# Maxima 27 steps ahead, first maxima by key halves, token rows on ScalarE's queue

## The chip, the cores and the metric

The kernel runs on all eight cores of one Trainium2 chip, the same program on each, one launch. A core has five engines that run their own instruction streams and meet at semaphores: TensorE (PE, with its weight loads shown as PEld), VectorE (DVE), ScalarE (ACT), GpSimd (POOL) and SyncE (SP), which here only issues DMAs. ScalarE and GpSimd can issue DMAs too. The metric is the device time of one execution in microseconds, which is that of the slowest core. Lower is better.

## The reference, cut to what matters

The input is 4 sequences of 2048 tokens with 256 features. The first layer halves the features: the first 128 go through multi-head attention as they are, and through a second attention after Holt smoothing along the sequence. A feed-forward block and a mixture of experts follow.

```python
def mha(xin, wq, bq, wk, bk, wv, bv, wo, bo):          # H = 8 heads of 16
    q, k, v = ...                                      # xin @ w.T + b, by heads
    scores = einsum('bshd,bthd->bhst', q, k) / sqrt(16)
    a = softmax(scores, axis=-1)
    return einsum('bhst,bthd->bshd', a, v).reshape(b, s, 128) @ wo.T + bo

def holt(x, alpha=0.1, beta=0.1):                      # along the sequence
    level, trend = x[:, 0], 0
    nl = alpha * xt + (1 - alpha) * (level + trend)    # at each step t
    nt = beta * (nl - level) + (1 - beta) * trend

x1 = layernorm(xh + mha(xh, ...1), g1, be1)            # branch 0, xh = x[:, :, :128]
x2 = layernorm(xsh + mha(xsh, ...2), g2, be2)          # branch 1, xsh = holt(x)[:, :, :128]
y = concatenate([x1, x2])                              # then the feed-forward block
x = layernorm(x + layernorm(y + ff(y)))                # and then the experts
```

## The kernel before, in words

A core owns 1024 of the 2048 queries of one sequence and sees all 2048 keys. The attention is done in 32 **units**: two branches, two chunks of 512 queries, eight heads. A unit has 16 **steps**; a step multiplies one tile of 128 keys with the 512 queries into a score bank in PSUM (`score`, line 356), and ACT takes the exponential of it (line 590). Four steps later the quad is multiplied with the values (`weigh`, line 373).

The softmax needs each query's maximum before the scores are exponentiated. The maxima are made ahead of time, as **max jobs**: 16 for each unit, each a matmul of 128 queries with 512 keys (`max_scores`, line 339). Two jobs fill a pair of PSUM banks, and DVE reduces the pair (line 613). With a unit's last pair done, `split_max` (line 622) leaves the negated maxima of 512 queries as columns; SP's `load_rows` turns them into a row of the stacked queries by four small DMAs (line 259), waits for them, and copies that row to the other half by one more DMA (line 263). The first score of the unit waits for that row (`await_score`). The max jobs run `LEAD` = 31 steps ahead of the scores: the first 31 are done in a **run-in** ahead of the first step, and then each step of the attention carries one more job, until 31 steps from the end none is left. `attention_plan` writes out this order, with the side jobs of the units (projections of the second branch, sums of outputs and so on), and all engines follow it.

Keys and queries are stacked for the matmuls in two halves of 64 partitions: keys 0 to 1023 in half 0, keys 1024 to 2047 in half 1, and the queries in both. A max job or a score uses one half, and consecutive ones use the two halves in turn (`half_of`), so that the other half of the array is free for the work beside them. The stacking is done by DMA: SP stacks the keys (`stack_keys`, line 205, three DMAs for a half of a head) and POOL the queries (`stack_queries`, line 221, six for a head). They need the parts of the projections, which PE makes first (`project_qk`, line 315) and ACT and DVE split (lines 578 and 661). A head's first max job waits for all of its stacks (`wait_stacked`).

Ahead of the first max job PE also makes the values of branch 0 (`project_v`, line 321) and the Holt states of the 16 tiles (`sum_states`, lines 425 and 428), which need the token rows `hx` and five smaller loads on SP's queue. Between the max jobs of the run-in stand the join of the states (line 436), four times a state piece (`level_of_states`, line 449) and a token piece (`levels`, line 456) of the smoothed sequence, and a filler matmul after most pairs (`keep_busy`, line 441).

Behind row load 0, SP's queue holds five loads of constants (lines 273 to 275), and behind each of the next ones the key stacks of a later head; with the second branch, units 8 on, keys and queries are stacked anew while the feed-forward weights are loaded (line 767).

## Time and profile before

| | |
|---|---|
| Median of 3 runs | 656.34 us (655.3 to 658.23) |
| Profiled execution | 656.64 us |
| Its span on the slowest core, core 5 | 654.9 us |
| Spans of all eight cores | 646.8 to 654.9 us; core 4 650.3 |
| Busy on core 5: PE, DVE, ACT, POOL | 608.1, 496.1, 384.1, 168.0 us |
| Mean granted TensorE clock of core 5 | 0.975 of full |

The profile is of one execution. Times are in microseconds from the first instruction of the core; a row of the timeline has the start, the duration (of several instructions merged, with their count), engine, line, operation, what is written and read, and in brackets the idle time before it and what ended it. `SPq` and `POOLq` rows are DMA issues, not the transfers. The time of the execution is 1.7 us longer than the span.

### The profile page before, as it was taken

What the parts mean: (1) busy time and instruction counts of PE and PEld (TensorE: products, weight loads), DVE (VectorE), ACT (ScalarE), POOL (GpSimd) and SP (SyncE); (2) the same over time, 40 slices, a digit from 0 to 9 for tenths busy, and PEclk for the clock granted to TensorE, in tenths of its full rate; (3) what the DMA queues carried; (4) which work ended last, traced back from release to release, by engine and by line L of the source; (5) the groups of instructions that cost most, each with busy time, mean ns of one, the idle gap of its engine ahead of it and who ended that gap; (6) DMA issues with size and microseconds to landing.
All of it is one profiled execution on the core that took longest, in us unless ns stands there. A gap on an engine that the chain in (4) does not pass through costs nothing. (4 is left out here: it accounts for less than half of the span.)

```text
span 654.9 us, 10055 instructions; the slowest of 8 cores (646.8 to 654.9 us)
## 1 busy us (share of the span) xinstructions
PE 608.1 (93%) x3634; PEld 334.7 (51%) x3634; DVE 496.1 (76%) x665; ACT 384.1 (59%) x727; POOL 168.0 (26%) x208
## 2 busy tenths in 40 slices
PE   7999999999999999999999998899896899999995
PEld 3553333334333333333333332498775788888884
DVE  4688988777889979889878885378797859654445
ACT  3038878777778868878778878567441242222221
POOL 3997001211683620000000001221205313232331
PEclk8799999999999999999999999899898989999998
DMA  7554100000253320100000000291004111112210
GB/s 199 156 157 103 51 25 1 0 2 1 69 135 97 97 73 26 26 1 2 0 2 1 1 2 0 80 315 74 2 2 111 55 44 56 60 50 98 64 49 33
DMA packets 39753, 38.01 MB, mean 58 GB/s; under 512 B 24198, under 2 KB 28312, under 8 KB 39672
## 3 DMA queue, kind: packets, MB, share of 16 engines
q1 hardware_dynamic: 35544, 28.17, 15.7%
q0 software_dynamic: 4016, 9.19, 4.9%
q8 instruction: 30, 0.49, 0.3%
q14 instruction: 19, 0.16, 0.1%
q10 hardware_dynamic: 144, 0.00, 0.0%
HBM read 23.51 MB, written 1.11 MB: 38 GB/s over the span
## 5 line engine op out<-in xcount | busy, mean ns | idle before, releaser
L613 DVE TENSOR_REDUCE max_part<-p_pair 128x1 f32<-128x1024 f32 x256 | 305.2, 1220 | 51.3 <-PE p_pair L339 49.7
L590 ACT ACTIVATE prob<-p_score 128x512 f32<-128x512 f32 x512 | 270.4, 603 | 75.6 <-PE p_score L356 75.6
L339 PE MATMUL p_pair<-k_rows,q_rows 63*128 63x512 f32 x512 | 197.5, 463 | 15.0 <-ACT prob L590 5.5
L356 PE MATMUL p_score<-q_rows,k_rows 64*128 64x512 f32 x512 | 200.1, 465 | 2.8 <-ACT prob L590 2.8
L339 PEld LDWEIGHTS p_pair<-k_rows,q_rows 63*128 63x128 f32 x512 | 83.2, 185 | 188.1 <-ACT prob L590 140.6
L373 PE MATMUL p_av<-prob,v_ones 128*32 128x512 f32 x1024 | 136.4, 604 | 2.6 <-ACT prob L590 0.7
L356 PEld LDWEIGHTS p_score<-q_rows,k_rows 64*128 64x128 f32 x512 | 82.8, 184 | 12.8 <-ACT prob L590 12.5
L1394 DVE TENSOR_TENSOR act_lo<-gated,act_hi 128x512 fp32r<-128x512 f32 x52 | 51.1, 983 | 44.4 <-ACT act_hi L1283 43.5
L1298 ACT ACTIVATE gated<-p_unit 128x512 f32<-128x512 f32 x36 | 21.6, 599 | 105.4 <-PE p_unit L1088 88.2
L1691 POOL TENSOR_TENSOR gated<-gated,cw_all 128x512 f32<-128x512 f32 x32 | 43.2, 1351 | 90.7 <-ACT gated L1298 83.1
L1086 PE MATMUL p_unit<-h_feat,w_experts_high 128*128 128x512 f32 x144 | 57.9, 402 | 3.1 <-DVE gated L1386 3.0
L1087 PE MATMUL p_unit<-h_feat,w_experts_high 128*128 128x512 f32 x144 | 57.5, 400 | 0.0
L1088 PE MATMUL p_unit<-h_feat,w_experts_low 128*128 128x512 f32 x144 | 57.3, 398 | 0.0
L221 POOL DMA_DIRECT2D q_rows<-y_feat x96 | 45.9, 486 | 34.1 <-PE p_score L356 22.2
L1086 PE MATMUL p_acc<-w_experts_high,act_hi 128*128 128x256 f32 x144 | 41.8, 290 | 4.5 <-DVE act_lo L1394 4.5
L1283 ACT ACTIVATE act_hi<-gated 128x512 fp32r<-128x512 f32 x52 | 32.6, 628 | 19.3 <-DVE gated L1386 10.6
L830 POOL TENSOR_TENSOR z_scale<-z_var_eps,z_power 128x8 f32<-128x8 f32 x1 | 1.7, 1667 | 159.7 <-DVE z_var_eps L682 159.7
L1088 PE MATMUL p_acc<-w_experts_high,act_lo 128*128 128x256 f32 x144 | 41.0, 285 | 0.0
L1087 PE MATMUL p_acc<-w_experts_low,act_hi 128*128 128x256 f32 x144 | 40.9, 284 | 0.0
L373 PEld LDWEIGHTS p_av<-prob,v_ones 128*32 128x32 f32 x1024 | 20.8, 108 | 35.2 <-issue 18.4
L1386 DVE TENSOR_TENSOR gated<-p_unit,gated 128x512 f32<-128x512 f32 x36 | 24.5, 681 | 11.3 <-POOL gated L1691 9.0
L1086 PEld LDWEIGHTS p_unit<-h_feat,w_experts_high 128*128 128x128 f32 x144 | 27.4, 190 | 8.9 <-DVE gated L1386 3.8
(195 smaller groups left out, 704.0 us busy)
## 6 DMA issues: line engine op xcount, KB each, us to landing
cw_all<-cw_kept SPq DMA_DIRECT2D x32, 256.0 KB, 3.1
w_raw<-in_experts SPq DMA_DIRECT2D x17, 384.0 KB, 12.7
k_rows<-k_part SPq DMA_DIRECT2D x96, 64.0 KB, 2.1
q_rows<-y_feat POOLq DMA_DIRECT2D x96, 64.0 KB, 2.6
q_rows<-max_neg SPq DMA_DIRECT2D x128, 0.5 KB, 2.1
ff_raw<-in_ff POOLq DMA_DIRECT2D x8, 256.0 KB, 3.6
x_feat<-in_x_feat SPq DMA_DIRECT2D x4, 256.0 KB, 6.5
x_in<-in_x_own SPq DMA_DIRECT2D x2, 512.0 KB, 6.9
```

Source lines behind the costliest of these rows:

```text
L221: queue.dma_start(qs[SIDE * half + j:SIDE * (half + 1):ROW_STEP, h, :].bitcast(F32), q_part[part][h:DH:H, :].bitcast(F32)).then_inc(done, 16)
L339: done = nc.tensor.matmul(banks[:, side, :], qs[row:row + MAX_ROW, h, q0:q0 + T], ks[row:row + MAX_ROW, h, kc * C:(kc + 1) * C], start=Tru ...
L356: nc.tensor.matmul(bank[:, :], ks[row:row + SIDE, h, key:key + T], qs[row:row + SIDE, h, c * C:(c + 1) * C], start=True, stop=True).then_i ...
L373: last = nc.tensor.matmul(p_av[32 * j:32 * j + 2 * DK, :], va[branch][:, col:col + 2 * DK], prob[quad % 2][:, j, :], start=(quad == 0), st ...
L590: nc.scalar.activation(prob[k // QUAD % 2][:, k % QUAD, :], bank[:, :], ACT.Exp, scale=1.0 / DK ** 0.5).then_inc(act_read, 1)
L613: nc.vector.reduce_max(mpart[n % 2][:, t, kc:kc + 1], pair, AX.X).then_inc(dve_read, 1)
L1086: nc.tensor.matmul(dst, lhs[0], rhs[0], start=start, stop=False)
L1087: nc.tensor.matmul(dst, lhs[0], rhs[1], start=False, stop=False)
L1088: return nc.tensor.matmul(dst, lhs[1], rhs[0], start=False, stop=stop)
L1283: nc.scalar.activation(act_hi[side][:, :], gated[side][:, :], ACT.Copy).then_inc(high_made, 1)
L1394: nc.vector.tensor_tensor(act_lo[side][:, :], gated[side][:, :], act_hi[side][:, :].bitcast(F32), ALU.subtract).then_inc(operand, 1)
L1691: nc.gpsimd.tensor_tensor(gated[side][:, :], gated[side][:, :], cwb[:, n % CW_BUFS, :], ALU.mult).then_inc(weighted, 1)
```

## The change

The lead is 27 instead of 31 steps. The 16 max jobs of unit 0 are ordered by key halves: the first eight use half 1 only, the next eight half 0, so a pair's two matmuls are on the same half, and the first of them waits for half 1 of keys and queries alone; for this the semaphores of the stacks are kept by half. The 1 MB of token rows `hx` is issued on ScalarE's queue behind its first copy of the projections, not on SP's. The values and states stand in the order that the plan writes, and PE's wait for all projection parts ahead of them moves to the two places that need a score bank. In the run-in, a state piece or a token piece stands after two pairs of three, and a filler of 192 columns instead of 128 after every third pair; after the first pair there is a filler in another bank. In the diff the lines that only carry the new semaphores through are left out.

```diff
@@ -33,7 +33,7 @@
 KEYS = S // HALVES
 HALF_TILES = NT // HALVES
 MAX_JOBS = TC * NCH
-LEAD = 2 * MAX_JOBS - 1
+LEAD = 2 * MAX_JOBS - 5
 WEIGH_LAG = 3
 
 
@@ -44,11 +44,11 @@
 ROW_STEP = SIDE // DK
 MAX_ROW = SIDE - 1
 PADS_BY_DVE = 3
-STACK = HALVES * len(Q_PART)
+STACK = len(Q_PART)
 QK_CHUNKS = NCH + OCH
 QK_ORDER = [("k", 2), ("k", 3), ("q", 0), ("q", 1), ("k", 0), ("k", 1)]
 V_TILES = 2 * TC
-LEVELS_FIRST, LEVELS_STRIDE = QUAD, 8
+IDLE = 3 * T // 2
 WARM_UPS = 2
 LATER = ("ff_bias1", "ff_bias2", "gate_bias", "lower")
 VW = DK + 1
@@ -68,9 +68,13 @@
     return k % HALVES, k // HALVES
 
 
-def half_of(m):
-
-    return (m + LEAD + 1) % HALVES
+def max_of(m):
+
+    j = m % MAX_JOBS
+    if m < MAX_JOBS:
+        half = 1 - j // HALF_TILES
+        return half, j % HALF_TILES // 2, j % 2, half
+    return (m + LEAD + 1) % HALVES, j // 2 % TC, j // 2 // TC, j // 2 // TC
 
 
 def attention_plan():
...
@@ -102,20 +105,30 @@
             into.append(("split", (m - 1) // MAX_JOBS))
 
 
+    def values(i):
+        dve_at["v", 0, i * V_TILES] = len(dve_at)
+        run_in.append(("v", 0, i * V_TILES))
+
+    for i in range(NT // V_TILES):
+        values(i)
     run_in.append(("states",))
-    made = 0
+    pieces = 0
     for m in range(LEAD):
-        if m == HALVES:
+        block(m, run_in)
+        pair = m // HALVES
+        if m % HALVES == 0:
+            continue
+        if pair == 0:
             run_in.append(("join_states",))
-        if m % LEVELS_STRIDE == LEVELS_FIRST and len(act_at) < NCH:
-            act_at["levels", len(act_at)] = len(act_at)
-            run_in.append(("level_states", len(act_at) - 1))
-        block(m, run_in)
-        if m % HALVES and m > LEVELS_FIRST:
+            run_in.append(("keep_busy_apart",))
+        elif pair % 3 == 0 or pieces == 2 * NCH:
             run_in.append(("keep_busy",))
-        if made < len(act_at) and ((m + 1 - LEVELS_FIRST) % LEVELS_STRIDE == LEVELS_STRIDE // 2 or m == LEAD - 1):
-            run_in.append(("levels", made))
-            made += 1
+        else:
+            i = pieces // 2
+            if pieces % 2 == 0:
+                act_at["levels", i] = len(act_at)
+            run_in.append(("levels" if pieces % 2 else "level_states", i))
+            pieces += 1
     for n in range(UNITS_A):
         for k in range(NT):
             jobs = []
...
@@ -219,14 +233,14 @@
             for half in (1, 0):
                 for j, part in enumerate(Q_PART):
                     queue.dma_start(qs[SIDE * half + j:SIDE * (half + 1):ROW_STEP, h, :].bitcast(F32),
-                                    q_part[part][h:DH:H, :].bitcast(F32)).then_inc(done, 16)
-
-        def wait_stacked(engine, h, branches):
-
-            engine.wait_ge(stacked[h], 16 * STACK * branches)
-            engine.wait_ge(first_queries[h], 16 * STACK)
+                                    q_part[part][h:DH:H, :].bitcast(F32)).then_inc(done[half][h], 16)
+
+        def wait_stacked(engine, h, branches, half):
+
+            engine.wait_ge(stacked[half][h], 16 * STACK * branches)
+            engine.wait_ge(first_queries[half][h], 16 * STACK)
             if branches == 2:
-                engine.wait_ge(later_queries[h], 16 * STACK)
+                engine.wait_ge(later_queries[half][h], 16 * STACK)
 
 
         @block.sync
@@ -236,18 +250,16 @@
                 sp.dma_start(xT[:, c * C:(c + 1) * C], a["x_feat"][:, c * C:(c + 1) * C]).then_inc(x_loaded[c], 16)
             sp.dma_start(bv[:, :, :], a["bias_v"]).then_inc(bv_loaded, 16)
             for dst, src in ((carry[:, :], a["holt_carry"]), (first[:, :], a["x0_rows"]), (lout[:, :, :], a["holt_out"]),
-                             (hx[:, :, :], a["x_half"].rearrange("(c t) f -> t c f", t=T)),
                              (lin[:, :], a["holt_in"]), (lstate[:, :, :], a["holt_state"])):
                 sp.dma_start(dst, src).then_inc(holt_loaded, 16)
             sp.dma_start(sel[:, :], a["quad_sum"]).then_inc(sel_loaded, 16)
 
-            def first_keys(h):
+            def first_keys(h, half):
 
                 sp.wait_ge(ones_set, h + 1)
-                for half in (1, 0):
-
-                    sp.wait_ge(parts_ready, QK_CHUNKS if half == 0 else 2)
-                    stack_keys(sp, h, half)
+
+                sp.wait_ge(parts_ready, QK_CHUNKS if half == 0 else 2)
+                stack_keys(sp, h, half)
 
             def load_rows(n):
 
@@ -263,8 +275,11 @@
                 sp.dma_start(qs[SIDE + MAX_ROW:SIDE + MAX_ROW + 1, h, c * C:(c + 1) * C].bitcast(F32), row
                              ).then_inc(rows_loaded[n % 2], 16)
 
-            for h in range(3):
-                first_keys(h)
+            first_keys(0, 1)
+            first_keys(0, 0)
+            for h in range(1, 3):
+                for half in (1, 0):
+                    first_keys(h, half)
             for n in range(UNITS_A):
                 load_rows(n)
                 if n == 0:
...
@@ -305,6 +321,10 @@
 
                     pe.wait_ge(dve_read, n - PAIRS + 1)
                 return p_dve[n % PAIRS]
+
+            def idle(bank, src, columns):
+
+                nc.tensor.matmul(bank[:, 0:columns], src[:, 0:T], src[:, 0:columns], start=True, stop=True)
 
             def project_qk(bank, branch, i):
 
@@ -326,12 +346,16 @@
             def max_scores(m):
 
                 branch, c, h = unit_of(m // MAX_JOBS)
-                j = m % MAX_JOBS
-                half, t, kc = half_of(m), j // 2 % TC, j // 2 // TC
+                half, t, kc, _ = max_of(m)
                 side = m % 2
-                if j == 0 and c == 0:
-
-                    wait_stacked(pe, h, branch + 1)
+                if m < MAX_JOBS:
+                    if m % HALF_TILES == 0:
+
+                        wait_stacked(pe, h, 1, half)
+                elif m % MAX_JOBS == 0 and c == 0:
+
+                    for i in range(HALVES):
+                        wait_stacked(pe, h, branch + 1, i)
                 if side == 0:
                     banks = dve_banks(("max", m // 2))
                 banks = p_dve[DVE_AT["max", m // 2] % PAIRS]
@@ -438,12 +462,19 @@
 
             def keep_busy():
 
-                nc.tensor.matmul(p_av[:, 2 * DH:3 * DH], xT[:, 0:T], xT[:, 0:DH], start=True, stop=True)
+                idle(p_av, xT, IDLE)
+
+            def keep_busy_apart():
+
+                pe.wait_ge(parts_ready, QK_CHUNKS)
+                idle(p_act[SCORES - 1], xT, IDLE)
 
             def level_of_states(i):
 
                 bank = act_bank(("levels", i))
                 if i == 0:
+
+                    pe.wait_ge(parts_ready, QK_CHUNKS)
 
                     pe.wait_ge(states_set, 1)
                 nc.tensor.matmul(bank[:, :], states[:, :], lstate[:, i * TC:(i + 1) * TC, :].rearrange("s t u -> s (t u)"),
...
@@ -487,10 +517,6 @@
 
                     pe.wait_ge(parts_ready, i - SCORES + 1)
                 project_qk(p_act[i % SCORES], 0, i).then_inc(qk_made, 1)
-            for t0 in range(0, NT, V_TILES):
-                project_v(0, t0)
-
-            pe.wait_ge(parts_ready, QK_CHUNKS)
             for job in RUN_IN:
                 if job[0] in jobs:
                     jobs[job[0]](*job[1:])
@@ -577,6 +603,9 @@
                 act.wait_ge(qk_made, i + 1)
                 nc.scalar.activation(part_of[x][0][:, c * C:(c + 1) * C], p_act[i % SCORES][:, :], ACT.Identity,
                                      bias=bias_of(0, x)).then_inc(hi_made, 1)
+                if i == 0:
+
+                    act.dma_start(hx[:, :, :], a["x_half"].rearrange("(c t) f -> t c f", t=T)).then_inc(holt_loaded, 16)
 
             for job in RUN_IN:
                 if job[0] in jobs:
@@ -607,10 +636,10 @@
             def take_max(m):
                 if m % 2 == 0:
                     return
-                n, j = m // MAX_JOBS, m % MAX_JOBS
-                t, kc = j // 2 % TC, j // 2 // TC
+                n = m // MAX_JOBS
+                _, t, _, col = max_of(m)
                 pair = full(("max", m // 2))[:, :, :].rearrange("p a c -> p (a c)")
-                nc.vector.reduce_max(mpart[n % 2][:, t, kc:kc + 1], pair, AX.X).then_inc(dve_read, 1)
+                nc.vector.reduce_max(mpart[n % 2][:, t, col:col + 1], pair, AX.X).then_inc(dve_read, 1)
 
             def split_max(n):
 
...
```

## Rows read from the trace of the kernel before

**Rows 1.** SP's queue: row loads of units 14, 15, 23 (start, us, issues).
```profile
203.56 2.42 SPq L259 DMA_DIRECT2D q_rows<-max_neg  x4
208.14 0.56 SPq L263 DMA_DIRECT2D q_rows<-q_rows  x1
...
214.17 2.41 SPq L259 DMA_DIRECT2D q_rows<-max_neg  x4
...
305.03 2.36 SPq L259 DMA_DIRECT2D q_rows<-max_neg  x4
308.88 0.55 SPq L263 DMA_DIRECT2D q_rows<-q_rows  x1
```

**Rows 2.** Score matmuls (line 356) near the end of attention, core 5.
```profile
398.10:408.67 10.57, 5.05 (x16) 1.98 (x16) 1.00 0.02 0
```

**Rows 3.** Timeline of core 5, first maxima and scores of units 0, 1 and 2.
```profile
44.40 0.73 PE L356 MATMUL p_score<-q_rows,k_rows 64*128 64x512 f32 x2
...
55.47 0.78 PE L339 MATMUL p_pair<-k_rows,q_rows 63*128 63x512 f32 x2
...
66.69 0.81 PE L356 MATMUL p_score<-q_rows,k_rows 64*128 64x512 f32 x2
```

**Rows 4.** Timeline of core 5 ahead of the first maximum.
```profile
5.79 5.87 SPq L241 DMA_DIRECT2D holt_lin<-in_holt_in  x1
...
14.92 3.08 POOL L221 DMA_DIRECT2D q_rows<-y_feat  x6 [9.75 <-DVE y_feat L661]
...
18.39 1.26 PE L428 MATMUL p_av<-x_half,holt_lout 128*32 128x128 f32 x32
...
20.60 0.55 PE L339 MATMUL p_pair<-k_rows,q_rows 63*128 63x512 f32 x2 [0.95 <-DMA k_rows<-k_part]
```

**Rows 5.** Busy time, granted clock (after POOL) and DMA, cores 4 and 5.
```profile
22.00:29.00 7.00, 7.00 (x33) 3.78 (x32) 6.34 (x7) 0.60 (x1) 6.36 (x11) 0.99 0.63 168
...
22.00:29.00 7.00, 7.00 (x23) 3.86 (x21) 4.00 (x4) 0.60 (x1) 6.36 (x12) 0.52 0.62 155
```

**Rows 6.** Timeline of PE on core 4 in the run-in.
```profile
31.88 0.50 PE L339 MATMUL p_pair<-k_rows,q_rows 63*128 63x512 f32 x2
32.31 0.49 PE L441 MATMUL p_av<-x_feat 128*128 128x128 f32 x2
32.73 1.12 PE L449 MATMUL p_score<-holt_state,holt_states 32*128 32x512 f32 x2
...
40.39 1.16 PE L456 MATMUL p_score<-holt_lin,x_half 128*128 128x128 f32 x8
```

**Rows 7.** Timeline of PE on core 5 behind the attention.
```profile
421.92 0.39 PE L1087 MATMUL p_unit<-y_feat,w_ff 128*128 128x512 f32 x1
422.15 0.39 PE L1088 MATMUL p_unit<-y_feat,w_ff 128*128 128x512 f32 x1
```

**Rows 8.** The page's costliest groups: weight loads of the maxima, mean ns second.
```profile
L339 PEld LDWEIGHTS p_pair<-k_rows,q_rows 63*128 63x128 f32 x512 | 83.2, 185 | 188.1 <-ACT prob L590 140.6
```

**Rows 9.** Timeline of DVE on core 5, start of unit 13.
```profile
202.11 1.23 DVE L613 TENSOR_REDUCE max_part<-p_pair 128x1 f32<-128x1024 f32 x1 [0.28 <-PE p_pair L339]
203.37 0.16 DVE L622 TENSOR_REDUCE max_neg<-max_part 128x4 fp32r<-128x8 f32 x1
```

**Rows 10.** Landing of line 263's DMA on core 5, 32 issues.
```profile
DMA to landing us min/median/max: 1.7/1.7/3.3
```

**Rows 11.** SP's queue on core 5, row loads of units 0 to 2.
```profile
39.12 0.57 SPq L263 DMA_DIRECT2D q_rows<-q_rows  x1
...
46.51 2.73 SPq L259 DMA_DIRECT2D q_rows<-max_neg  x4
...
53.54 0.56 SPq L263 DMA_DIRECT2D q_rows<-q_rows  x1
...
57.86 2.46 SPq L259 DMA_DIRECT2D q_rows<-max_neg  x4
...
64.47 0.56 SPq L263 DMA_DIRECT2D q_rows<-q_rows  x1
```

28 lines of the change are left out of this document (14 added, 14 removed).

## The prediction

> **What bounds the kernel now.** I read the views in this order: the cores' spans, busy time by stage, then the timeline of the run-in, the timeline of SP's queue, and one attention unit. The profiled execution took 656.64 us, 654.9 of them the span of its slowest core, core 5; all sums below are made on core 5 against that time. It is 0.3 us above the median of the runs, 656.34, so 0.3 is taken off at the end.
>
> Only the run-in and the attention differ after the change. Attention is 32 units of 16 steps, and a unit without side jobs takes 10.61 us (one row load on SP's queue to the next, [rows 1]). The reader should see in [rows 2] that the last 31 steps, which carry no maxima, run at the same pace, 16 score matmuls in 10.57 us: a maximum runs beside a score on the other half of the array and is free there. So the four maxima that the lead of 27 moves from the run-in into the attention cost nothing in it, and what counts is when the units start. The first score starts at 44.40, unit 1 at 55.47, unit 2 at 66.69 [rows 3]. What the reader should keep in mind is the chain that feeds a unit: last maximum, split on DVE, four small DMAs (line 259), their landing, one more DMA (line 263), its landing, first score.
>
> **The start of the maxima.** In the kernel before, the first maximum starts at 20.60 and its wait ended with a DMA of key rows; the Holt states before it on PE ended at 18.39 + 1.26 = 19.65 [rows 4]. The first maximum will now need only half 1 of keys and queries. All of both halves is there by 20.60, and POOL's first six query DMAs start at 14.92, half 1 first [rows 4], so the half is there earlier; I take the states' end, 19.7, a gain of 0.9 (bounds 0 and 0.9).
>
> The token rows move from SP's queue to ScalarE's. On SP the next load, L241 holt_lin, stands 5.87 us in its issue [rows 4]; that stop goes, and SP comes to the key rows earlier. ScalarE issues one DMA between its first two copies; the nearest bounds for that are nothing and the 5.87 us. On an empty queue I take it near nothing, since it is the load after the token rows that stood. The Trainium skill, "DMA: Bandwidth & Descriptors", section "Issuing engines are not separate DMA queues", speaks against this part: all issuing engines share the same 16 DMA engines, so another queue saves issue time alone. By that rule the key rows would land no earlier, the first maximum would stay at 20.6 and the sum would be up to 0.9 larger. The trace cannot settle it; it shows only the stopped issue.
>
> Removed waits on PE (all projections' parts) go to the filler and the level pieces; the parts are done long before those, so they cost nothing. Waits doubled per half are on semaphores that are already set.
>
> **The run-in on PE.** Durations at full clock come from core 4, whose granted clock between 22 and 29 us was 0.99 of 2.4 GHz where core 5 had 0.52, mostly the level of 1.2 GHz [rows 5]. There a pair of maxima on two halves takes 0.43 (31.88 to 32.31; 0.07 less than its own span of 0.50, since the next work starts under its end) and a 128-column filler 0.42 (to 32.73). A state piece has a span of 1.12, a token piece 1.16 [rows 6]; less the same 0.07 they take 1.05 and 1.09. New costs:
> - The first eight pairs have both matmuls on one half, so they follow each other. Lower bound nothing; upper bound another 0.43. The nearest row is a chain of same-type matmuls at one matmul per 0.23 us (421.92 to 422.15, [rows 7]); I take +0.23, 0.66 a pair.
> - The 192-column filler: +0.11 from its 64 columns more, half of what 128 columns add, so 0.53.
>
> The Trainium skill, "TensorE: Matmul & The Clock Gate", section "The mechanism" of its part on packing, says that a weight load overlaps a running matmul only in another row group; then each such pair would pay one more weight load, 185 ns in its row [rows 8], and the split would come an estimated 1.5 us later than I take it. The chain at 0.23 us, with new weights for each matmul, speaks against it on the whole array; no row shows it on a half.
>
> From the first maximum to the start of the eighth pair PE has: seven pairs 4.6, the state join (about a filler's time, 0.4) and the first filler 0.9, two state pieces 2.1, two token pieces 2.2, two fillers 1.1, together 10.9; hence 30.6. Its matmuls end at 31.3, the reduce takes 1.23 [rows 9], so the split is at 32.5. DVE, at 1.2 a pair, is not the limit. After that pair PE has two state pieces, two token pieces, five pairs of 0.43 and two fillers, 7.5 us, ready for the first score at 38.8. The row load: 0.2 to SP, then 3.85 (quiet, 305.03 to 308.88) to 4.58 (busy, 203.56 to 208.14) to the second DMA [rows 1], then 1.7 to 3.3 to land [rows 10]: 38.3 to 40.6. I take 39.0: **the first score comes 5.4 us earlier**. If core 5's half clock stays, 3.4 us of this go.
>
> **Where the gain is given back.** Behind row load 0, SP issues five constant loads and six key stacks; its row load 1 comes 7.4 us after the second DMA of load 0 (39.12 to 46.51) and then needs 7.03 us to its own second DMA (53.54), where a quiet one needs 3.85 [rows 11]. After the change: second DMA of load 0 at 36.9, row load 1 at 44.3 (its split, 4.3 us into unit 0, is at 43.3, so the queue binds), second DMA at 51.3, landed at 53.2. PE would be there at 39.0 + 11.07 = 50.1. So unit 1 starts at 53.2, 2.3 earlier than before, after a wait of 3.1 us on PE in which ACT and DVE run dry too. Bounds: 50.1 if the backlog is gone, 55.5 if it is tied to POOL's query stacks, which don't move.
>
> Unit 2: split at 57.5, row load at 57.7, then 3.85 to 6.61 (57.86 to 64.47, [rows 11]), then 1.7 to 3.3: 63.3 to 67.6. PE is there at 53.2 + 11.22 = 64.4. Middle of both: 65.4, **1.3 us earlier than before**. Of the 5.4 us, 4.1 are lost to these two row loads.
>
> **The shorter lead afterwards.** In a plain unit the first step's maxima end where the reduce starts, at 202.11, so the unit starts at 201.7 and the next at 212.3. The split is at 203.37 [rows 9]; 0.2, 3.85 and 1.7 later the row has landed, 209.1: 3.2 us in hand. A lead shorter by 4 steps takes a quarter of a unit, 2.65, of this: **about 0.5 us stays**. It is enough when the queues are quiet. In units 11 to 17, where keys and queries of the second branch are stacked, the seven row loads take 4.45 to 5.82 instead of 3.85, and a landing takes up to 3.3; two of these units are long enough by their side jobs, five are not. Each of the five waits between 0.23 (4.58 less 3.85 less 0.5) and 1.8 (with the slow landing). The load now starts later against the stacks that crowd it, so I take 0.35: 1.75 us (bounds 0 and 9). Normalising before the last unit's turn moves four steps too; DVE has no maxima left then, nothing waits.
>
> **Sum.** 656.64 - 1.3 + 1.75 = 657.1 against the profiled time; 0.3 less against the median: **656.8 us, no change**. 0.5%, 3.3 us, is about what a measurement of this kernel tells from no change: faster is below 653.1, slower above 659.6.
>
> **Rivals.**
> 1. *The early start is kept.* Constants and keys are issued some 2 us earlier while POOL's stacks stay, so row loads 1 and 2 find emptier queues, and the 0.5 us in hand suffice later: 5.4 us, 651.0. For it: no lasting cause holds the queue at 7 us. Against: on core 5 load 1 had 7 us before too.
> 2. *The lead is too short* (the slower side). Place: the first score of units 11 to 17, PE waits for line 263. It decides from 0.5 us of delay on. If the busy loads keep their times with the slow landing, five units pay some 1.3 us each, 6.5: 656.8 + 6.5 - 1.75 = 661.5. For it: the seven crowded loads. Against: they start 2.65 us later than the stacks now.
> 3. *ScalarE stands in the issue* as SP did: 5.87 less the short idle time there delays every later projection copy by some 5 us: 656.8 + 5.2, less about 2 that the row loads wait anyway, 660. Against: the queue is empty, and the token rows' own issue was not the one that stood.
> 4. *The start is not earlier on the slowest core*, because the half clock returns or queries are late: unit 2 as before or a little later, 656.8 + 1.3 = 658.1. For it: in the one stretch of [rows 5] two cores with the same program have both clocks.
>
> **How the numbers follow.** Forecast 0.47, rival 1 0.24, rival 2 0.21, rival 3 0.03, rival 4 0.05. The forecast's own range is 653.5 to 659.5. Rival 1 puts 0.22 on faster and 0.02 on no change; rival 2 0.20 on slower; rival 3 all on slower, rival 4 on no change; the forecast's own bounds leave 0.04 faster and 0.03 slower. Together: faster 0.26, same 0.48, slower 0.26. The range reaches to both rivals' times with a margin for the neighbouring bounds: 650.5 to 662.5.
>
> **What would show it.** First maximum at 19.7 and split at about 32.5; first score near 39; then gaps of some microseconds on PE before units 1 and 2, ended by line 263's DMA; gaps of a few tenths before units 11 to 16; the last unit's pace unchanged. It is wrong if unit 1 starts near 50 (rival 1), if the gaps in units 11 to 16 pass 1 us (rival 2), or if PE waits for the token rows ahead of the states, which no term here counts.

## The result: slower, by 2.4%

| | before | after |
|---|---|---|
| median of four runs of each, us | 657.29 (655.3 to 718.89) | 674.19 (668.1 to 681.67) |
| profiled execution, us | 656.64 | 668.1 |
| span of its slowest core, us | 654.9 (core 5) | 666.3 (core 6) |

The ratio is 1.0237, with a 95% interval of 1.0143 to 1.033. Medians are of all runs of a kernel and can lie higher than its ratio says, since ratios leave disturbed runs out.

The cores of the changed kernel, with span and mean granted clock (1 is 2.4 GHz):

```profile
core 0: 657.8 us, clock 0.978
core 1: 662.7 us, clock 0.979
core 2: 663.5 us, clock 0.981
core 3: 663.6 us, clock 0.971
core 4: 664.4 us, clock 0.963
core 5: 658.4 us, clock 0.990
core 6: 666.3 us, clock 0.966
core 7: 666.3 us, clock 0.960
```

From core 5 of before (654.9) to core 6 of after (666.3) there are 11.4 us. The first score comes 2.5 later (44.40 to 46.88), attention takes 12.4 more (371.2 to 383.6), and what follows takes 3.5 less (before, that part took 233.7 to 239.3 on the eight cores, longest on core 5). Counted from unit 2, core 6 is 4.1 late there (70.75 against 66.69 [rows 3]), and 10.8 are added from there to the last score. So there are two losses, a late start and something in the attention, and not every core has both.

**The run-in** first on core 5 of after, which kept the clock (start, us; it answers to [rows 3, 4, 6]):

```profile
19.02 0.40 PE L449 MATMUL p_av<-holt_first,holt_carry 2*32 2x128 f32 x2 [0.49 <-DMA x_half<-in_x_half]
19.35 1.08 PE L452 MATMUL p_av<-x_half,holt_lout 128*32 128x128 f32 x32
20.36 0.73 PE L363 MATMUL p_pair<-k_rows,q_rows 63*128 63x512 f32 x2
...
23.59 0.73 PE L363 MATMUL p_pair<-k_rows,q_rows 63*128 63x512 f32 x2
24.25 1.16 PE L487 MATMUL p_score<-holt_lin,x_half 128*128 128x128 f32 x8
...
26.00 0.59 PE L327 MATMUL p_av<-x_feat 128*128 128x192 f32 x2
26.52 0.73 PE L363 MATMUL p_pair<-k_rows,q_rows 63*128 63x512 f32 x2
27.18 1.12 PE L480 MATMUL p_score<-holt_state,holt_states 32*128 32x512 f32 x2
...
39.70 0.49 PE L380 MATMUL p_score<-q_rows,k_rows 64*128 64x512 f32 x1
```

The states wait 0.49 for the token rows, the first maximum follows on the states' end, a same-half pair takes 0.66 (23.59 to 24.25), the filler 0.52 (26.00 to 26.52), and the first score comes at 39.70, 4.7 us earlier than on this core before [rows 3]. The split there is this row of DVE:

```profile
33.19 0.16 DVE L651 TENSOR_REDUCE max_neg<-max_part 128x4 fp32r<-128x8 f32 x1
```

Core 6 runs the same order (busy times by stretch, granted clock behind POOL; core 5 of after follows):

```profile
28.00:32.00 4.00, 4.00 (x13) 2.69 (x13) 2.13 (x2) 0.60 (x1) 3.92 (x8) 0.50 0.29 98
32.00:36.00 4.00, 4.00 (x8) 1.41 (x8) 1.79 (x4) 0.00 (x0) 3.71 (x8) 0.50 0.21 66
```

```profile
28.00:32.00 4.00, 4.00 (x18) 2.33 (x18) 2.99 (x4) 0.60 (x1) 3.71 (x8) 1.00 0.22 82
32.00:36.00 4.00, 4.00 (x19) 2.15 (x20) 3.60 (x4) 0.60 (x1) 3.65 (x7) 1.00 0.22 59
```

TensorE is busy throughout on both, but core 6 stands at 1.2 GHz and does 21 matmuls where core 5 does 37. Cores 3, 4, 6 and 7 fell to 1.2 GHz in the run-in and stayed there for 17.1 to 27.3 us, some of it behind their first score (45.4 to 47.5; on core 6 from 27.7 to 55.0); cores 0, 1, 2 and 5 did so for 0 to 3.4 us (39.0 to 40.6). Before, no core had more than 10.2 us ([rows 5] shows a part of core 5's 6.8).

**The row loads.** What TensorE waited for, core 6 and then core 1 of after (us in total, times, longest):

```profile
PE p_pair L363 <- DMA q_rows<-q_rows: 10.7, 10, 4.6
```

```profile
PE p_pair L363 <- DMA q_rows<-q_rows: 14.0, 8, 4.8
```

All eight cores have such a row, 8.3 to 14.0 us; before, five had none and the others 0.3, 1.0 and 3.6. On every core the longest or second longest wait stands ahead of unit 11. On core 6, SP's queue, POOL, then PE:

```profile
176.94 2.50 SPq L271 DMA_DIRECT2D q_rows<-max_neg  x4
184.56 0.55 SPq L275 DMA_DIRECT2D q_rows<-q_rows  x1
```

```profile
176.13 1.10 POOL L796 DMA_DIRECT2D ff_raw<-in_ff  x2
177.22 2.87 POOL L235 DMA_DIRECT2D q_rows<-y_feat  x6
...
183.42 2.87 POOL L235 DMA_DIRECT2D q_rows<-y_feat  x6
```

```profile
187.84 0.51 PE L363 MATMUL p_pair<-k_rows,q_rows 63*128 63x512 f32 x1 [4.61 <-DMA q_rows<-q_rows]
```

The load comes 0.81 us behind two DMAs of 256 KB and among six of 64 KB. From its first issue to its last 7.62 us go by, where a quiet one needs 3.85 [rows 1]. Sizes and median times to landing (us) between 175 and 190:

```profile
ff_raw<-in_ff POOLq DMA_DIRECT2D x4, 256.0 KB, 4.2
q_rows<-y_feat POOLq DMA_DIRECT2D x14, 64.0 KB, 3.2
q_rows<-max_neg SPq DMA_DIRECT2D x4, 0.5 KB, 4.9
```

On core 5 of before the same load started 3.1 us ahead of the same burst, and took 5.49:

```profile
168.37 2.36 SPq L259 DMA_DIRECT2D q_rows<-max_neg  x4
173.86 0.55 SPq L263 DMA_DIRECT2D q_rows<-q_rows  x1
```

```profile
171.47 1.10 POOL L767 DMA_DIRECT2D ff_raw<-in_ff  x2
172.56 2.87 POOL L221 DMA_DIRECT2D q_rows<-y_feat  x6
```

The wait has an aftermath on core 6: TensorE, all but idle from 184 to 188, comes back at 1.2 GHz for 3.4 us. All eight cores have such a stretch at unit 11, of 3.4 to 6.8 us.

```profile
184.00:188.00 4.00, 0.16 (x2) 0.20 (x4) 0.00 (x0) 0.00 (x0) 3.92 (x7) 1.00 0.59 166
188.00:192.00 4.00, 4.00 (x20) 1.42 (x19) 2.35 (x2) 1.76 (x4) 3.70 (x8) 0.57 0.36 120
```

### The profile page after: what moved, and what is told of

The parts are those of the page before. It is cut to its first block and busy times, and to the rows that moved or that the text cites. A ratio compares the mean times of both kernels' runs of the same rounds, so it can differ in the third digit from the quotient of the medians.

```text
span 666.3 us, 10068 instructions; the slowest of 8 cores (657.8 to 666.3 us)
## 1 busy us (share of the span) xinstructions
PE 618.9 (93%) x3618; PEld 337.0 (51%) x3618; DVE 496.0 (74%) x665; ACT 384.9 (58%) x728; POOL 169.1 (25%) x208
## 5 line engine op out<-in xcount | busy, mean ns | idle before, releaser
L363 PE MATMUL p_pair<-k_rows,q_rows 63*128 63x512 f32 x512 | 206.9, 475 | 19.9 <-DMA q_rows<-q_rows 10.3
L380 PE MATMUL p_score<-q_rows,k_rows 64*128 64x512 f32 x512 | 206.4, 473 | 2.3 <-ACT prob L619 2.3
L363 PEld LDWEIGHTS p_pair<-k_rows,q_rows 63*128 63x128 f32 x512 | 86.7, 191 | 200.0 <-ACT prob L619 147.2
L397 PE MATMUL p_av<-prob,v_ones 128*32 128x512 f32 x1024 | 138.6, 613 | 2.3 <-ACT prob L619 0.7
L380 PEld LDWEIGHTS p_score<-q_rows,k_rows 64*128 64x128 f32 x512 | 85.1, 188 | 11.1 <-ACT prob L619 10.8
L1423 DVE TENSOR_TENSOR act_lo<-gated,act_hi 128x512 fp32r<-128x512 f32 x52 | 49.9, 960 | 43.9 <-ACT act_hi L1312 43.4
L1720 POOL TENSOR_TENSOR gated<-gated,cw_all 128x512 f32<-128x512 f32 x32 | 44.9, 1404 | 86.0 <-ACT gated L1327 84.5
L235 POOL DMA_DIRECT2D q_rows<-y_feat x96 | 46.0, 486 | 40.9 <-PE p_score L380 30.7
L397 PEld LDWEIGHTS p_av<-prob,v_ones 128*32 128x32 f32 x1024 | 20.9, 108 | 36.4 <-issue 18.4
L1115 PEld LDWEIGHTS p_acc<-w_experts_high,act_hi 128*128 128x128 f32 x144 | 27.4, 190 | 7.4 <-DVE act_lo L1423 6.1
L1115 PEld LDWEIGHTS p_unit<-h_feat,w_experts_high 128*128 128x128 f32 x144 | 27.7, 192 | 6.8 <-DVE gated L1415 1.5
```

Of the source, the lines that this page charges most:

```text
L235: queue.dma_start(qs[SIDE * half + j:SIDE * (half + 1):ROW_STEP, h, :].bitcast(F32), q_part[part][h:DH:H, :].bitcast(F32)).then_inc(done[h ...
L363: done = nc.tensor.matmul(banks[:, side, :], qs[row:row + MAX_ROW, h, q0:q0 + T], ks[row:row + MAX_ROW, h, kc * C:(kc + 1) * C], start=Tru ...
L380: nc.tensor.matmul(bank[:, :], ks[row:row + SIDE, h, key:key + T], qs[row:row + SIDE, h, c * C:(c + 1) * C], start=True, stop=True).then_i ...
L397: last = nc.tensor.matmul(p_av[32 * j:32 * j + 2 * DK, :], va[branch][:, col:col + 2 * DK], prob[quad % 2][:, j, :], start=(quad == 0), st ...
L1115: nc.tensor.matmul(dst, lhs[0], rhs[0], start=start, stop=False)
L1423: nc.vector.tensor_tensor(act_lo[side][:, :], gated[side][:, :], act_hi[side][:, :].bitcast(F32), ALU.subtract).then_inc(operand, 1)
```

## The experiments

Theory A: the lead of 27 leaves too little for the row loads, and TensorE pays. Theory B: the new run-in holds the clock low; which part of it had to be found. Expectations count every late start of a unit (11 to 18 us a core in the changed kernel); the table has the row of the view of waits (8.3 to 14.0), which puts some to other releasers. Half clock is the length, on cores 0 to 7 of the profiled execution, of the stretches at 1.2 GHz that began between 17 us and the first score; the long ones run on into unit 0. Where there is no ratio, the median of the kernel before beside that one was 661.69 (halves alternate), 660.13 (pieces denser) and 662.38 (state pieces cut).

| kernel | median, us | ratio (95%) | row waits, us a core | half clock, us |
|---|---|---|---|---|
| after | 674.19 | 1.0237 (1.0143 to 1.033) | 8.3 to 14.0 | 3, 0, 0, 17, 24, 0, 27, 27 |
| lead 31 | 668.92 | 1.0114 (1.0036 to 1.0193) | 0 to 1.5 | 0, 31, 31, 3, 3, 0, 44, 34 |
| lead 29 | 674.58 | 1.0155 (1.0068 to 1.0242) | 0.2 to 6.3 | 41, 27, 27, 0, 34, 0, 27, 38 |
| before, lead 27 | 682.51 | 1.0342 (1.0261 to 1.0423) | 7.5 to 14.4 | 44, 38, 0, 41, 27, 38, 41, 41 |
| halves alternate | 682.26 | none | 8.7 to 13.7 | 41, 38, 0, 0, 34, 17, 34, 34 |
| burst later | 669.24 | 1.019 (1.0132 to 1.0248) | 5.1 to 12.6 | 27, 0, 24, 41, 0, 0, 27, 17 |
| before, pieces denser | 671.27 | none | 0 to 0.4 | 44, 34, 41, 48, 0, 31, 0, 48 |
| lead 31, more fillers | 667.52 | 1.0097 (1.0041 to 1.0154) | 0 to 1.2 | 7, 7, 14, 31, 21, 3, 0, 24 |
| before, few fillers | 656.76 | 0.9965 (0.9916 to 1.0015) | 0 to 2.4 | 21, 3, 0, 0, 21, 3, 7, 17 |
| the same, token rows on ScalarE | 659.06 | 1.0029 (0.9989 to 1.0069) | 0 to 3.3 | 14, 0, 34, 31, 17, 3, 27, 0 |
| lead 31, pieces spaced | 668.01 | 1.0164 (1.0093 to 1.0235) | 0 | 48, 27, 24, 7, 44, 38, 31, 14 |
| lead 27, pieces spaced | 676.12 | 1.0283 (1.0231 to 1.0335) | 7.5 to 13.0 | 34, 27, 0, 34, 17, 0, 0, 24 |
| lead 31, both pieces together | 664.81 | 1.0109 (1.0064 to 1.0153) | 0 | 44, 3, 27, 44, 3, 38, 31, 3 |
| lead 31, no state pieces | 658.35 | 0.9984 (0.9934 to 1.0034) | 1.5 to 3.5 | 0, 0, 0, 21, 0, 3, 0, 0 |
| lead 31, no token pieces | 659.07 | 1.001 (0.998 to 1.004) | 0 | 27, 24, 24, 38, 24, 27, 31, 34 |
| lead 31, state pieces on 128 rows | 663.92 | 0.9988 (0.9926 to 1.0051) | 0 to 2.4 | 0, 0, 0, 27, 0, 0, 0, 27 |
| lead 31, state pieces cut | 667.58 | none | 0 to 1.9 | 44, 38, 21, 27, 3, 3, 31, 0 |
| lead 27, state pieces on 128 rows | 673.8 | 1.0178 (1.0105 to 1.0252) | 8.8 to 14.9 | 24, 0, 0, 0, 0, 0, 0, 0 |

One more, the kernel before with two fillers at the start of its run-in, measured 1.0025 (0.9975 to 1.0074).

The half clock of one execution varies from core to core, so it helps to count cores over all the runs that the ratios use. A mean granted clock under 0.965 over the whole span had 2 of 464 cores of the kernel before, 10 of 24 of the changed kernel and 6 of 24 with the lead of 31; with that lead and more fillers 3 of 56, pieces spaced 12 of 32, both pieces together 10 of 32, no state pieces 1 of 56, no token pieces 16 of 80, state pieces on 128 rows 0 of 40; with the lead of 27 and 128 rows 3 of 24.

**The lead.** Undone (31), half undone (29, one line too), and set to 27 in the kernel before, where the level pieces have to move closer to find room:

```diff
-LEAD = 2 * MAX_JOBS - 5
+LEAD = 2 * MAX_JOBS - 1
```

> The changed kernel with the lead put back to 31, all else as changed. Theory A (the lead of 27 leaves 0.3 to 0.5 us in hand between the landing of a unit's row and its first score, and PE pays what a crowded row load takes beyond it, 11 to 18 us on a core): the waits before units 3 to 30 fall below 1 us in all, the attention takes 371 to 376 us, the time is 655 to 661. Theory B (the new order of the run-in holds TensorE at its lower clock for up to 27 us on some cores, and that is the loss): long half-clock stretches stay, the first score comes at 45 to 49 on those cores, and the time stays at 666 to 674.

> The changed kernel with a lead of 29. Theory A: 1.6 to 1.8 us in hand, so only unit 11 waits by much, 2.5 to 3 us, others 0 to 0.5 us, 3 to 5 us from unit 3 on: a third of the loss of the changed kernel; time 658 to 665. Theory B: as the changed kernel, 666 to 674.

```diff
-LEAD = 2 * MAX_JOBS - 1
+LEAD = 2 * MAX_JOBS - 5
...
-LEVELS_FIRST, LEVELS_STRIDE = QUAD, 8
+LEVELS_FIRST, LEVELS_STRIDE = QUAD, 6
```

> The kernel before with the lead of 27 alone (its level pieces every 6 steps instead of 8, so that all four fit into the shorter run-in). Theory A: the same waits as in the changed kernel, about 4 us at unit 11 and about 1 us at each of units 12, 14, 15, 16 and 28, 9 to 14 us from unit 3 on; the first score 2 to 4 us earlier than before; time 664 to 670. Theory B: no such waits, time 652 to 656.

The row waits follow the lead in either frame: 0 to 1.5 us a core at 31, up to 6.3 at 29, up to 14.4 at 27. Theory A is shown. But the kernel with the lead undone is still 1.1% slower, with no row wait to speak of: its cores with the clock had the first score at 40.4 to 43.4 us, the others at 50.8 to 57.8.

**The burst.** POOL's stacks held back, one head to a unit:

```diff
-                pool.wait_ge(act_full, ACT_AT["score", step_of(OCH * H - H + k, NT - 1)] + 1)
+                pool.wait_ge(act_full, ACT_AT["score", step_of(OCH * H - H + k + 2, 8)] + 1)
```

> The changed kernel with POOL's query stacks of the second branch held back, one head to a unit, until score 8 of units 10, 11, 12 and so on; in the changed kernel four heads go one behind the other from 177 to 195 us. Theory (the shorter lead moved the row loads into this burst): the waits at units 11, 12, 14, 15 and 16, 7 to 9 us a core together, fall below 2 us together, row waits of 4 to 8 us a core are left, and at equal clock a core gets 5 to 7 us shorter: ratio 1.01 to 1.018. Rival (the load is late by itself with 27 steps, whatever POOL issues): the same units wait as before, 11 to 18 us a core, ratio 1.024.

Half met. The wait at unit 11 fell from some 4 us to 1.1 to 1.7 on six cores; on cores 1 and 5 it stayed at 4.0 to 4.1. Ahead of this unit the two 256 KB loads and one head's stacks still go out beside the row load. The waits at units 12, 14 and 15 are gone, but that at unit 16, 0 to 1.1 in the changed kernel, grew to 1.0 to 1.7 on all eight cores, and that at unit 18 from 0.5 at most to 1.4 at most; the moved stacks now reach into these units. So moving POOL's transfers moves a part of the wait with them.

**The halves and the fillers.** Alternating halves in unit 0's pairs, and both halves awaited, as before; with the lead of 31 a filler behind every pair; in the kernel before, a filler behind each third pair only, and with it the token rows moved as in the change:

```diff
-    if m < MAX_JOBS:
-        half = 1 - j // HALF_TILES
-        return half, j % HALF_TILES // 2, j % 2, half
     return (m + LEAD + 1) % HALVES, j // 2 % TC, j // 2 // TC, j // 2 // TC
...
-                if m < MAX_JOBS:
-                    if m % HALF_TILES == 0:
-
-                        wait_stacked(pe, h, 1, half)
-                elif m % MAX_JOBS == 0 and c == 0:
+                if m % MAX_JOBS == 0 and c == 0:
```

> The changed kernel with unit 0's maxima in the old order again, a pair's two matmuls on two halves, lead 27 and all else as changed. Theory A: the waits stay at 11 to 18 us, time 664 to 674. Theory B, if the same-half pairs are what drops the clock: no core holds the lower clock for over 11 us in the run-in, the first score is at 37 to 41 on all cores, and the time falls by 3 to 7 us, to 662 to 668. If the clock drops all the same, another part of the run-in is the cause.

```diff
             run_in.append(("levels" if pieces % 2 else "level_states", i))
             pieces += 1
+            run_in.append(("keep_busy",))
```

> The changed kernel with the lead of 31 and a filler after every pair from the second on, level pieces' pairs too (192 columns), all else as changed. Theory B1: the share of cores under 0.965 falls from a third (with the lead of 31 alone) to below 15%, and the time to 653 to 661. Theory B2: unchanged, a third or more, 664 to 670.

```diff
-        if m % HALVES and m > LEVELS_FIRST:
+        if m % HALVES and m > LEVELS_FIRST and m // HALVES % 3 == 0:
```

> The kernel before, lead 31, with one edit: the filler only after every third pair. Theory B1: 30 to 70% of the cores under 0.965, half-clock stretches of 17 us and more in the run-in, 664 to 678 us. Theory B2: as the kernel before or up to 2 us faster, 652 to 660.

```diff
-                             (hx[:, :, :], a["x_half"].rearrange("(c t) f -> t c f", t=T)),
...
+                if i == 0:
+
+                    act.dma_start(hx[:, :, :], a["x_half"].rearrange("(c t) f -> t c f", t=T)).then_inc(holt_loaded, 16)
```

> The kernel before with the filler after every third pair only, and with the load of the token rows on ScalarE's queue as in the change. Theory: SP's issue of 5.87 us for the next transfer goes, nothing else is touched: first maximum about 1 us earlier than the 20.6 us of before, score 0 up to 1 us earlier, ratio 0.99 to 1.0. Rival: ScalarE's issue holds its other work, or the transfers collide, and the first maximum comes no earlier: ratio 1.0 to 1.005.

Alternating halves alone are no cure: six cores are left at half clock. Too few fillers are not the cause either: the kernel before does with a third of them, and 1 of its 80 cores had a mean clock under 0.965. But more fillers help the clock: 3 of 56 cores instead of 6 of 24 under that mark, so theory B1 was right about the clock there, though not about the time, which stayed at 1.0097. The eight fillers more take an estimated 4.2 us themselves, at the 0.52 of the row above, and the profiled execution still has four cores with 14 to 31 us of half clock. The token rows on ScalarE's queue, alone, bring the first maximum no earlier (median over the cores 20.9, against 20.6 without); on seven cores the states then wait 0.6 to 3.5 us for the token rows.

**The level pieces.** Denser in the kernel before (the stride of 6 alone), and further apart in the changed one, at either lead:

```diff
-LEVELS_FIRST, LEVELS_STRIDE = QUAD, 8
+LEVELS_FIRST, LEVELS_STRIDE = QUAD, 6
```

> The kernel before, lead 31, with one edit: its level pieces follow each other every 6 steps instead of every 8, so all of them lie ahead of step 26; fillers as before. No row waits beyond units 1 and 2 on any theory. Theory B1 (TensorE's clock stays low in the run-in where fillers are few): fillers are as many as before, so as the kernel before, below 15% of the cores under a mean clock of 0.965, 655 to 662 us. Theory B2 (the denser level pieces are what holds it low): 30 to 60% of the cores, half-clock stretches of 27 us and more, 664 to 675 us.

```diff
-        elif pair % 3 == 0 or pieces == 2 * NCH:
+        elif pair % 2 == 0:
...
+    run_in.append(("levels", NCH - 1))
```

> The changed kernel with the lead of 31 and with a level piece after every second pair of maxima instead of after two of three (the last piece behind the run-in's maxima), so that only the order of the run-in (values, states, halves) and the hx queue differ from the kernel before. Theory: the two causes are the short lead and the dense pieces, and both are gone: row waits of 0 to 2 us a core, half clock no more than the kernel before has it (20 us on few cores), score 0 of unit 0 at 40 to 45 us, ratio 0.99 to 1.005. Rival: the low clock comes from the rest of the new order (values and states ahead of the maxima, the earlier start): half clock for 25 to 44 us on three or more cores as with the lead of 31 alone, score 0 at 50 to 58 us there, ratio 1.01.

```diff
-        elif pair % 3 == 0 or pieces == 2 * NCH:
+        elif pair in (2, 4, 6, 8):
```

> The changed kernel with its lead of 27 and the first five of the eight level pieces spaced two pairs apart (the last four follow on the last four pairs, since thirteen pairs have no more room). Theory: the row waits of 11 to 18 us stay as they are and the clock in the run-in improves in part: ratio 1.008 to 1.02 against 1.024 of the changed kernel, stretches of half clock on fewer cores. Rival (the clock is low because the run-in begins earlier, whatever the pieces): ratio 1.02 to 1.03, half clock on four or more cores for 17 us or more.

Denser pieces alone put six cores of the kernel before at half clock, and all its six runs took 670.4 to 674.9. But spacing them did not cure the changed kernel: with one piece for two pairs, as in the kernel before, it kept the loss. So the theory that their distance is what counts fell. In the traces so far, where the clock fell in the run-in behind 24 us, a state piece had just run, most often with few or no token matmuls beside it; where it rose, a token piece had just run, and at most half a state piece. Three kernels take that apart: both pieces of a level together, no state pieces, no token pieces.

```diff
             if pieces % 2 == 0:
                 act_at["levels", i] = len(act_at)
-            run_in.append(("levels" if pieces % 2 else "level_states", i))
+                run_in.append(("level_states", i))
+                run_in.append(("levels", i))
```

> The changed kernel with the lead of 31 and with both pieces of a level behind one pair of maxima (the state piece and at once the token pieces), the next pair without a piece, the third with the filler; the same work in all. Theory S (the clock falls and stays low where a state piece of 1.12 us runs without a token piece near it): half clock for over 20 us on one core at most, ratio 0.995 to 1.005. Rival L (it is the load: the engine has no idle time in the run-in): as with the lead of 31 alone, 30 to 44 us on half of the cores, ratio 1.01.

```diff
-                nc.tensor.matmul(bank[:, :], states[:, :], lstate[:, i * TC:(i + 1) * TC, :].rearrange("s t u -> s (t u)"),
-                                 start=True, stop=False)
...
-                                            start=False, stop=(j == TC - 1))
+                                            start=True, stop=True)
```

> The changed kernel with the lead of 31 and without the four state pieces: the part of the Holt levels that comes from the carried states is left out, 4 x 1.12 us of TensorE's work. Theory S: half clock for over 20 us on one core at most, score 0 of unit 0 at 37 to 42 us, ratio 0.985 to 1.0. Rival L (load): the load falls by the same amount in the next kernel, and both get the same clock and time, ratio 1.0 to 1.005.

```diff
-                                 start=True, stop=False)
+                                 start=True, stop=True).then_inc(act_full, 1)
...
-                bank = p_act[ACT_AT["levels", i] % SCORES]
-                for j in range(TC):
-                    last = nc.tensor.matmul(bank[:, j * T:(j + 1) * T], hx[:, i * TC + j, :], lin[:, :],
-                                            start=False, stop=(j == TC - 1))
-                last.then_inc(act_full, 1)
+                pass
```

> The changed kernel with the lead of 31 and without the token pieces: the part of the Holt levels that comes from the token rows is left out, 4 x 1.16 us of TensorE's work, while the state pieces stay. Theory S: half clock for 20 to 44 us on three cores or more although the engine has less to do, ratio 1.005 to 1.015. Rival L (load): the same clock and time as without the state pieces, ratio 0.985 to 1.005.

The last two take away as much work and give opposite clocks: 1 of 56 cores under 0.965 without state pieces, 16 of 80 without token pieces. Core 4 of each between 30 and 38 us, first without state pieces, then without token pieces:

```profile
30.00:34.00 4.00, 3.32 (x19) 2.20 (x20) 3.96 (x5) 0.60 (x1) 3.65 (x7) 1.00 0.24 59
34.00:38.00 4.00, 3.98 (x22) 2.28 (x20) 4.00 (x5) 0.60 (x1) 3.78 (x6) 1.00 0.47 151
```

```profile
30.00:34.00 4.00, 4.00 (x8) 1.62 (x7) 3.38 (x3) 0.00 (x0) 3.71 (x8) 0.50 0.28 97
34.00:38.00 4.00, 4.00 (x11) 1.58 (x10) 2.65 (x5) 0.60 (x1) 3.65 (x8) 0.50 0.26 58
```

So it is not the load that holds the clock down (rival L). The place beside a token piece, which the first of the three tries, does not help either. The ratio of 1.001 without token pieces doesn't speak for full clock there: its run-in has 4 x 1.16 us less to do, so that with half clock the first scores come at 44.6 to 49.4 and not at 50.8 to 57.8.

**Rows or form.** The state piece fills 32 rows of the array, the token piece 128. Zeros bring the state piece to 128 rows; or it is cut into four matmuls like the token piece:

```diff
-                             (lin[:, :], a["holt_in"]), (lstate[:, :, :], a["holt_state"])):
+                             (lin[:, :], a["holt_in"]), (lstate[0:2 * NT, :, :], a["holt_state"])):
...
+                    pe.wait_ge(idle_set, 5)
...
+            for lo in (2 * NT, 4 * NT):
+                nc.gpsimd.memset(lstate[lo:2 * lo, :, :], 0.0).then_inc(idle_set, 1)
...
+                nc.gpsimd.memset(states[lo:2 * lo, :], 0.0).then_inc(idle_set, 1)
...
-                "holt_states": sb_early("holt_states", [2 * NT, DH]),
+                "holt_states": sb_early("holt_states", [T, DH]),
```

> The changed kernel with the lead of 31 and with the state pieces summed over 128 rows instead of 32: the 96 added rows of both operands are zeros that POOL writes in its idle time between 5 and 15 us, so the result and the number of columns stay. Theory R (the rows that a matmul fills count): half clock for over 20 us on one core at most, score 0 of unit 0 at 39 to 43 us on six cores or more, ratio 0.985 to 1.0. Rival F (the form of one long matmul counts): half clock for 30 to 44 us on half of the cores as with the lead of 31 alone, ratio 1.01.

```diff
-                nc.tensor.matmul(bank[:, :], states[:, :], lstate[:, i * TC:(i + 1) * TC, :].rearrange("s t u -> s (t u)"),
-                                 start=True, stop=False)
+                for j in range(TC):
+                    nc.tensor.matmul(bank[:, j * T:(j + 1) * T], states[:, :], lstate[:, i * TC + j, :], start=j == 0, stop=False)
```

> The changed kernel with the lead of 31 and with each state piece cut into four matmuls of 128 columns, each with its own weight load, still over 32 rows; the same sum, three weight loads more. Theory R: the clock stays as with the lead of 31 alone (30 to 44 us of half clock on half of the cores), ratio 1.01 or a little above. Rival F: half clock for over 20 us on one core at most, ratio 0.985 to 1.0.

In this order, the rows decide. On 128 rows six of eight cores have no half clock in the run-in, no core of 40 had a mean clock under 0.965, and the ratio goes from 1.0114 to 0.9988 (their intervals just overlap, 1.0036 to 1.0051), while one such matmul takes the same time at full clock (ns: shortest, median, longest; core 5 with the lead of 31, first 32 rows, then 128):

```profile
L480 PE MATMUL p_score<-holt_state,holt_states x8: 587/640/692, 21.3 to 35.1; 32*128 32x512 f32 x8
```

```profile
L481 PE MATMUL p_score<-holt_state,holt_states x8: 592/644/697, 21.5 to 35.3; 128*128 128x512 f32 x8
```

The cut pieces leave the clock low on five cores. The last kernel puts the 128 rows into the changed kernel and keeps its lead of 27:

> The changed kernel as it is, with its lead of 27, and only the state pieces summed over 128 rows instead of 32 (the added rows are zeros that POOL writes in its idle time). Theory: two causes that add up. The clock in the run-in stays full (half clock for over 20 us on two cores at most, score 0 of unit 0 at 38 to 41 us on the others), the row waits of 11 to 18 us a core stay, and the ratio falls from 1.024 to 1.005 to 1.015. Rival 1: the half clock was the whole loss and the earlier start pays for the row waits: 0.99 to 1.003. Rival 2: the row waits are the whole loss on the slowest core: 1.02 or above.

In the profiled execution, the fastest of six, seven cores keep the clock; their first scores come at 37.9 to 39.7. Core 1 of it:

```profile
26.00:30.00 4.00, 4.00 (x18) 2.15 (x16) 2.99 (x4) 0.60 (x1) 3.65 (x8) 1.00 0.28 91
30.00:34.00 4.00, 4.00 (x19) 2.07 (x18) 3.61 (x5) 0.45 (x1) 3.65 (x7) 1.00 0.19 57
```

```profile
PE p_pair L363 <- DMA q_rows<-q_rows: 11.8, 9, 3.9
```

The ratio of 1.0178 is a little above what was expected, and its interval reaches down into that range; it doesn't separate from the changed kernel's 1.0237. So with the pieces on 128 rows the lead of 27 costs about 1.9% (1.0178 against 0.9988), some 12.5 us of 657; this is not wholly at full clock, since in two of the three runs behind 1.0178 the slowest core had a mean clock of 0.954 and 0.964. The earlier start buys next to nothing back: the seven cores' median for the first score is 38.4 against 40.9 us on the six of the lead of 31, for unit 2 it is 65.7 against 66.3. At the lead of 31 the 32-row pieces cost about 1.3% (1.0114 against 0.9988). No kernel here is measurably faster than the one before.

## Why the prediction was wrong

- *First maximum 19.7, a gain of 0.9.* Held for the cores' median, which went from 20.6 to 19.8, but not on core 5, for which the sum was made: 20.60 to 20.36. There the states began 0.49 us late for want of the token rows (0.47 and 1.31 on cores 1 and 4, no such wait on the other five): the wait that the prediction named as a sign of being wrong and counted nowhere. The gain came from waiting for one half: with both awaited again (halves alternate) the median is 20.8, and the token rows' move alone gave nothing. The Trainium skill, "DMA: Bandwidth & Descriptors", section "Issuing engines are not separate DMA queues", had it that another queue saves issue time alone; by that rule, for the move alone, the run agrees.
- *Same-half pair 0.66, filler 0.53, split 32.5, first score 39.0.* Held on the cores with full clock: 0.66, 0.52, 31.8 to 34.1, and 39.0 to 40.6. The dearer pair by the Trainium skill's "TensorE: Matmul & The Clock Gate", section "The mechanism", with another 185 ns each, was not paid. The trace has the second weight load begin 0.11 us behind the first matmul, on the same half. But 0.66 was in part luck: the sum was 0.43 and 0.23, while in the trace each of the two matmuls takes 0.33, some 0.1 more than one of the chain [rows 7]. Why, no run shows.
- *Unit 1 waits 3.1 us, unit 2 starts 1.3 earlier.* The wait was about right on the cores that started early, 2.1 to 4.8 us. Unit 2 was not: on core 5 it starts at 66.55, 0.14 earlier than before. The two loads took back all of the gain, not 4.1 of 5.4.
- *The shorter lead afterwards: 1.75 us, bounds 0 and 9.* This step failed. That about 0.5 us stays in hand in a plain unit was right (0.4 to 0.6 from landing to first score, 3.2 before). That the crowded loads get easier because "the load now starts later against the stacks that crowd it" was the wrong way round. Ahead of unit 11 the load had been 3.1 us in front of POOL's burst and slid into it: 4.6 us of wait on core 6 instead of 0.35. Further waits of 0.2 to 2 us came at units 12, 14 to 16, and at units 3, 8, 18, 23, 28 and 30, of which the prediction named none. From unit 3 on they make 7.6 to 10.7 us a core against 1.75, past the upper bound on four cores; core 6's 10.7 are about the 10.8 that its attention is longer from unit 2 on. Much of it stood in the trace of before. On core 5 the time from a row's landing to its first score was 1.2 to 1.6 us at units 11, 12, 14 and 15, 1.8 to 2.0 at units 3, 23 and 30, and 2.6 at unit 16, not the 3.2 of a plain unit; less 2.65, and with the 0.14 that pass even when a unit waits, this gives an estimated 8.6 us.
- *Rival 2, the lead too short, 661.5, chance 0.21.* This was the mechanism and the first place. It was priced at 6.5 us for five units; the view of waits has 7.6 to 10.7 from unit 3 on, over 6 to 10 units.
- *Rival 4, half clock on the slowest core, 0.05.* It took core 5's half clock as chance. In the changed kernel it was the run-in's own work: with state pieces on 32 rows, in the new order, half of the cores fall for 17 to 27 us and start at 45 to 47 instead of 39. The sum had no term for this. The slowest core is the one that counts, and in all four runs it had a mean clock of 0.966 or less, so they seem to have this loss beside the row waits; the trace of one shows it.
- *ScalarE's issue near nothing.* Held: the issue took 0.8 us, and ScalarE's copies behind it ran on.

Open: what the row loads of units 8, 18 and 28 met, which had 3.1 us or more in hand on core 5 before; which part of the change makes the same 32-row pieces harmful, since the kernel before has them too and keeps its clock (denser pieces alone do it there, spacing alone or alternating halves alone do not undo it in the changed kernel, and the two were not undone together); why, with 128 rows, two cores of eight and one of eight still fall to 1.2 GHz at 19 to 21 us, before their first state piece, and stay there for 24 to 27; and whether row waits and clock add up exactly, since 1.0178 and 1.0237 overlap.

## What to carry to other kernels

When a lead or a due time shifts a small transfer, lay its new start on the timeline of the other queues, unit by unit: the question is which burst it now falls into, and a shift of a few us can cost more than the slack it takes. Read the time in hand for every unit, not for one plain unit. In a stretch where TensorE is busy but its clock is in doubt, look at the rows that the matmuls fill, not at the busy share alone, and try filling them with zeros, which cost no time here. A gain at the start is worth nothing where the next loads give it back, or while another core draws the slower start.

## What the runs showed of the hardware

- TensorE, busy 97% of the time and more, stood at 1.2 GHz for up to 48 us (27.3 in the changed kernel). In the changed order with the lead of 31, four pieces of 32 rows held it there: with them taken out, or filled to 128 rows, most cores stayed at 2.4 GHz. Spacing them or cutting them did not do it; more fillers did in part, at their own cost.
- A 32-row and a 128-row matmul of 512 columns take the same time, 640 and 644 ns.
- Small DMAs of 0.5 KB that land in 1.9 to 2.1 us on quiet queues took 4.6 to 5.8 beside two of 256 KB and six of 64 KB from another engine's queue.
- Two matmuls on the same half of the array follow each other at 0.33 us, so that a pair takes 0.66 where two halves take 0.43 [rows 6].
